# Attention on eight cores: scores of two key tiles in one PSUM tensor, one 128x2048 exponential per pair, and an earlier layer-norm apply in the tail

## The chip, the cores and the metric

One Trainium2 chip, eight cores. Every core runs the same program on its own sequence of 2048 tokens of width 1024. The metric is the device time of the slowest core, in microseconds (us), a median over runs. The engines are named as in the profile: PE (TensorE), PEld (its weight load), ACT (ScalarE), DVE (VectorE), POOL (GpSimd), SP (SyncE, which here only issues DMAs).

## What is computed

Causal attention with 16 heads of width 64 and rotary embedding, then a layer norm, then a mixture of experts (all 8 experts for every token, weighted by the top-2 router weights), then a second layer norm. The part that the larger half of the change touches:

```python
q = _apply_rope(q)
k = _apply_rope(k)
att = jnp.einsum('bhqd,bhkd->bhqk', q, k) * scale
att = jnp.where(causal[None, None], att, -jnp.inf)
att = jax.nn.softmax(att, axis=-1)
y = jnp.einsum('bhqk,bhkd->bhqd', att, v)
y = y.transpose(0, 2, 1, 3).reshape(Bx, Tx, C)
return jnp.einsum('btc,cd->btd', y, W_proj) + b_proj
...
x = _layernorm(x + attention(x))
x = _layernorm(x + moe(x))
```

## The kernel before

**Stages.** QKV projection (0 to 200 us of the profiled span), attention (200 to 676), output projection with the first layer norm and the router (676 to 1000), the experts (1000 to about 2367), and a tail with the second layer norm and the stores (to 2447).

**Attention, tiling.** The loop runs over 8 chunks `cch` of two heads (A and B), in each over 4 query blocks `Q` of 512 queries, and in each of those over `jmax = 4Q+4` key tiles `j` of 128 keys, 320 key tiles in all. The last four key tiles of a block lie on the causal diagonal: their width `w_` is 512, 384, 256 and 128 queries. The 4Q tiles before them are all 512 wide: 0, 4, 8 and 12 of them, 24 in a chunk.

**Attention, one key tile.** `emit_scores(j)` has PE write the scores of both heads (two matmuls, lines 635 and 641) to `psab0` or `psab1`, by `j % 2`: each is 128x1024 f32, head A in the first half and head B in the second. ACT then turns them into exponentials in one instruction (line 652, 128x1024 to bf16) in one of three buffers `attAB`. On the diagonal POOL multiplies 128x256 of it by the causal mask (line 660). `emit_av(j)` multiplies by the values, one matmul per head (lines 674 and 681), accumulating over j in `psy0` or `psy1`. After the block DVE copies `psy` out (line 699) and SP stores it.

**Attention, order.** Every engine runs its instructions in the order in which they are written out; waits are on semaphores. PE's order within a block is S(0), S(1), then for j from 2: AV(j-2), S(j); at the end AV(jmax-2), AV(jmax-1). S stands for the two score matmuls, AV for the two value matmuls. Both AV(j-2) and S(j) wait for the exponential of j-2 (and for its mask, on the diagonal), which is kept in `exp_tok[j % 2]`:

```python
E.w("pe", exp_tok[par], ...)        # in emit_scores(j), par = j % 2
E.w("act", tok_mm, t_cst, av_tok[ab])   # ab = j % 3, before the exponential
E.w("pe", exp_tok[par], tok_vones)  # in emit_av(j)
```

So while ACT works on one of `psab0` and `psab1`, PE may write the other. DVE meanwhile prepares the next chunk's q and k (`emit_rope`, lines 516 to 539), whose 128x2048 instructions stand on DVE among the copies of `psy`.

**Tail.** The last pair of the experts' stage is number 31 (expert 7, tokens 1536 to 2047). While it runs, `stage_stats(0)` and `stage_stats(1)` form the second norm's sums for the first two blocks of 512 tokens. Behind it stand, on PE, the 8 groups of `emit_down(31, m)` (8 matmuls each, line 1130), each followed on DVE by an add to `acc` (line 1140). A group must wait for the add of the group two before it, since there are two tensors `pd`. Then comes `stage_apply(0, ...)`: PE spreads two rows over 128 partitions (lines 246 and 248, in f32) and DVE does 16 instructions on `acc` (lines 255 and 258), with a store to `out` after every second one. `stage_apply(1)`, `stage_stats(2)` and `(3)` and `stage_apply(2)` and `(3)` follow.

Of the kernel before, what the change touches and what calls it, by code (L numbers as in the profile page):

```python
# [269 lines left out]
def build_nc():  # L270
# [41 lines left out]
    with ExitStack() as st:  # L312
# [57 lines left out]
        with ExitStack() as s12:  # L370
# [116 lines left out]
            with ExitStack() as s2:  # L487
                b2 = s2.enter_context
                kpadB = b2(nc.sbuf_tensor("kpadB", [128, 8 * T], BF16))
                attAB = [b2(nc.sbuf_tensor(f"attAB{i}", [128, 1024], BF16))  # L490
                         for i in range(3)]
                ytst = [b2(nc.sbuf_tensor(f"ytst{i}", [65, 1024], BF16))
                        for i in range(2)]
                pe_end = E.bar()
# [45 lines left out]
                                 "dve")  # L540
                    return (tok_z, tok_t2), tok_z

                with nc.psum_tensor("psab0", [128, 1024], F32) as psab0, \
                     nc.psum_tensor("psab1", [128, 1024], F32) as psab1, \
                     nc.psum_tensor("psy0", [128, 1024], F32) as psy0, \
                     nc.psum_tensor("psy1", [128, 1024], F32) as psy1:
                    psAB = [psab0, psab1]
# [56 lines left out]
                    av_tok = [None, None, None]  # L604
                    evac_tok = [None, None]
                    spill_tok = [None, None]
                    qi = 0
                    for cch in range(8):
# [3 lines left out]
                        for Q in range(4):  # L612
                            if Q == 2 and cch + 1 < 8:
                                rope_prev[(cch + 1) % 2], rope_q[cch + 1] = \
                                    emit_rope(cch + 1, rope_prev)
                                rope_prev[(cch + 9) % 2], rope_k[cch + 1] = \
                                    emit_rope(cch + 9, rope_prev)
                            tq0 = Q * 512
                            jmax = 4 * Q + 4
                            qp = qi % 2  # L620

                            def jslice(j):
                                tqs = max(tq0, 128 * j)
                                return tqs, tq0 + 512 - tqs

                            def emit_scores(j):
                                par = j % 2
                                ab = j % 3
# [6 lines left out]
                                mA = pe.matmul(  # L635
                                    psAB[par][:, 0:w_],
                                    qkraw[:, kcol + 128 * j:kcol + 128 * j + 128],
                                    qkraw[:, qcol + tqs:qcol + tq0 + 512],
                                    start=True, stop=True)
                                E.tk(mA, "pe")  # L640
                                mB = pe.matmul(  # L641
                                    psAB[par][:, 512:512 + w_],
                                    kpadB[:, cch * T + 128 * j:cch * T + 128 * j + 128],
                                    qkraw[:, qcol + tqs:qcol + tq0 + 512],
                                    start=True, stop=True)
                                tok_mm = E.tk(mB, "pe")
                                E.w("act", tok_mm, t_cst, av_tok[ab])
                                src3 = psAB[par][:].rearrange(
                                    "p (b t) -> p b t", t=512)[:, :, 0:w_]
                                dst3 = attAB[ab][:].rearrange(  # L650
                                    "p (b t) -> p b t", t=512)[:, :, 0:w_]
# [4 lines left out]
                                if 128 * j >= tq0:  # L656
                                    E.w("pool", tok_e, t_cm)
                                    mdst = attAB[ab][:].rearrange(
                                        "p (b t) -> p b t", t=512)[:, :, 0:128]
                                    mi = nc.gpsimd.tensor_tensor(  # L660
                                        mdst, mdst,
                                        cmask[:].unsqueeze(1)
                                        .broadcast_to((128, 2, 128)), ALU.mult)
                                    tok_e = E.tk(mi, "pool")
                                exp_tok[par] = tok_e

                            def emit_av(j):
                                par = j % 2
                                ab = j % 3
# [4 lines left out]
                                aA = pe.matmul(  # L674
                                    psy[qp][0:65, tqs - tq0:512],
                                    vaug[:, j * 1056 + hA * 66:
                                         j * 1056 + hA * 66 + 65],
                                    attAB[ab][:, 0:w_],
                                    start=(j == 0), stop=(j == jmax - 1))
                                E.tk(aA, "pe")  # L680
                                aB = pe.matmul(  # L681
                                    psy[qp][0:65, 512 + tqs - tq0:1024],
                                    vaug[:, j * 1056 + hB * 66:
                                         j * 1056 + hB * 66 + 65],
                                    attAB[ab][:, 512:512 + w_],
                                    start=(j == 0), stop=(j == jmax - 1))
                                av_tok[ab] = E.tk(aB, "pe")
# [362 lines left out]
        with ExitStack() as s5:  # L1050
# [55 lines left out]
            with nc.psum_tensor("pg0", [128, 512], F32) as pg0, \  # L1106
# [113 lines left out]
                for k, (e, tt) in enumerate(pairs):  # L1220
# [131 lines left out]
                    if e == NEXP - 1:  # L1352
# [51 lines left out]
```

How the kernel before makes its waits and increments, by code:

```python
    def tk(self, instr, key, step=1):  # L45
        self.cnt[key] += step
        instr.then_inc(self.sem[key], step)
        return (key, self.cnt[key])
# [1 line left out]
    def w(self, consumer, *tokens):  # L50
        eng = self.eng[consumer]
        for tok in tokens:
            if tok is None:
                continue
            key, val = tok
            ck = (consumer, key)
            if self.wcache.get(ck, 0) >= val:
                continue
            eng.wait_ge(self.sem[key], val)
            self.wcache[ck] = val
# [9 lines left out]
    def dma(self, ch, out, in_):  # L70
        eng = self.dmaeng[ch]
        if self.cnt[ch]:
            ck = ("q" + ch, ch)
            if self.wcache.get(ck, 0) < self.cnt[ch]:
                eng.wait_ge(self.sem[ch], self.cnt[ch])
                self.wcache[ck] = self.cnt[ch]
        return self.tk(eng.dma_start(out=out, in_=in_), ch, 16)
```

## Time and profile before

| | |
|---|---|
| median of 3 runs | 2449.19 us (2448.74 to 2670.95) |
| profiled execution: its time | 2448.72 us |
| its span on the slowest core (core 1) | 2447.1 us |
| spans of the eight cores | 2433.3 to 2447.1 us, mean granted clock 0.905 to 0.908 |
| busy, share of the span | PE 84%, ACT 38%, DVE 38%, POOL 7% |
| attention stage | 476 us of it |

The span runs from the first to the last instruction on a core. The granted clock is 1.00 at TensorE's 2.4 GHz and 0.50 at 1.2 GHz. A busy PE is not PE at its peak: a matmul's row gives the time from its start to its modelled end, which overlaps with the next matmul. Rows of a timeline that say x2 are two instructions merged.

### The profile page before, as it was taken

What the parts mean: (1) busy time and instruction counts of PE and PEld (TensorE: products, weight loads), DVE (VectorE), ACT (ScalarE), POOL (GpSimd) and SP (SyncE); (2) the same over time, 40 slices, a digit from 0 to 9 for tenths busy, and PEclk for the clock granted to TensorE, in tenths of its full rate; (3) what the DMA queues carried; (4) which work ended last, traced back from release to release, by engine and by line L of the source; (5) the groups of instructions that cost most, each with busy time, mean ns of one, the idle gap of its engine ahead of it and who ended that gap; (6) DMA issues with size and microseconds to landing.
All of it is one profiled execution on the core that took longest, in us unless ns stands there. A gap on an engine that the chain in (4) does not pass through costs nothing.

```text
span 2447.1 us, 27189 instructions; the slowest of 8 cores (2433.3 to 2447.1 us)
## 1 busy us (share of the span) xinstructions
PE 2066.5 (84%) x8806; PEld 867.0 (35%) x8806; DVE 931.3 (38%) x1981; ACT 940.3 (38%) x1336; POOL 160.9 (7%) x247
## 2 busy tenths in 40 slices
PE   7995777777746753999999999999999999999993
PEld 2442222222212211443443443443444444444431
DVE  2116322222025531444444444444444444444437
ACT  2223666666624511332332332332333333333540
POOL 1001121111110100000000000000000000000110
PEclk9997888887867876998998999998999999999996
DMA  6200111111054015201301301301202113001003
GB/s 154 49 7 22 27 27 27 29 26 27 9 146 116 18 36 172 69 18 35 121 18 35 121 18 35 121 18 48 108 26 100 49 35 121 24 30 52 18 1 138
DMA packets 71728, 137.45 MB, mean 56 GB/s; under 512 B 5708, under 2 KB 56269, under 8 KB 66982
## 3 DMA queue, kind: packets, MB, share of 16 engines
q1 hardware_dynamic: 59412, 83.95, 11.3%
q0 software_dynamic: 9632, 47.04, 6.1%
q10 hardware_dynamic: 2546, 4.72, 0.5%
q8 instruction: 74, 1.21, 0.2%
q14 instruction: 64, 0.52, 0.1%
HBM read 115.76 MB, written 16.84 MB: 54 GB/s over the span
## 4 chain that ended last, share of the span: by engine, by line
PE 74%; ACT 8%; DVE 7%; issue 4%; DMA 4%; POOL 2%; DVEq 0%; ACTq 0%; SPq 0%; POOLq 0%
PE pg L1283 19%; PE pu L1291 18%; PE pd L1130 17%; ACT attAB L652 6%; PE pq L443 3%; PE pp L866 3%; PE psy L674 3%; PE pv L464 2%; POOL attAB L660 2%; DVE acc L258 2%; PE psab L641 2%; PE psab L635 2%; PE psy L681 2%; DVE acc L255 2%; DMA wqk<-wqk 1%
## 5 line engine op out<-in xcount | busy, mean ns | idle before, releaser
L1304 ACT ACTIVATE sgt<-pg,gubs_s 128x512 bf16<-128x512 f32 x256 | 175.9, 687 | 952.8 <-PE pu L1291 952.8
L1283 PE MATMUL pg<-x1sl,wg 128*128 128x512 bf16 x2048 | 497.0, 387 | 23.4 <-DMA x1sl<-x_d 20.1
L1291 PE MATMUL pu<-x1sl,wg 128*128 128x512 bf16 x2048 | 489.6, 382 | 0.0
L1130 PE MATMUL pd<-as,wd 128*128 128x512 bf16 x2048 | 485.7, 381 | 3.7 <-DVE acc L1140 3.1
L652 ACT ACTIVATE attAB<-psab,consts_s 128x1024 bf16<-128x1024 f32 (+1 forms) x320 | 302.5, 984 | 193.4 <-PE psab L641 191.7
L1319 DVE TENSOR_SCALAR gct<-gct 128x512 bf16<-128x512 bf16 x256 | 75.3, 294 | 780.9 <-ACT uct L1312 780.9
L1283 PEld LDWEIGHTS pg<-x1sl,wg 128*128 128x128 bf16 x2048 | 202.2, 99 | 276.4 <-issue 42.6
L1291 PEld LDWEIGHTS pu<-x1sl,wg 128*128 128x128 bf16 x2048 | 202.3, 99 | 248.4 <-issue 12.0
L1130 PEld LDWEIGHTS pd<-as,wd 128*128 128x128 bf16 x2048 | 200.8, 98 | 248.3 <-issue 9.0
L674 PE MATMUL psy<-attAB,vaug 128*65 128x512 bf16 (+1 forms) x320 | 126.3, 395 | 139.9 <-POOL attAB L660 87.7
L1140 DVE TENSOR_TENSOR acc<-acc,pd 128x512 f32<-128x512 f32 x256 | 174.2, 681 | 9.6 <-PE pd L1130 9.6
L1312 ACT ACTIVATE uct<-pu,gub_s 128x512 bf16<-128x512 f32 x256 | 176.1, 688 | 0.0
L1308 ACT ACTIVATE gct<-pg,gub_s 128x512 bf16<-128x512 f32 x256 | 174.3, 681 | 0.0
L699 DVE CAST ytst<-psy 65x1024 bf16<-65x1024 f32 x32 | 38.9, 1218 | 263.8 <-PE psy L681 204.3
L635 PE MATMUL psab<-qkraw 128*128 128x512 bf16 (+1 forms) x320 | 129.4, 404 | 7.6 <-DVE qkraw L585 7.6
L674 PEld LDWEIGHTS psy<-attAB,vaug 128*65 128x65 bf16 x320 | 37.8, 118 | 265.8 <-issue 264.6
L641 PE MATMUL psab<-qkraw,kpadB 128*128 128x512 bf16 (+1 forms) x320 | 129.1, 403 | 0.0
L681 PE MATMUL psy<-attAB,vaug 128*65 128x512 bf16 (+1 forms) x320 | 126.6, 396 | 0.0
L660 POOL TENSOR_TENSOR attAB<-attAB,cmask_s 128x256 bf16<-128x256 bf16 x128 | 92.9, 735 | 472.2 <-ACT attAB L652 469.9
L1337 DVE TENSOR_TENSOR as<-gct,uct 128x512 bf16<-128x512 bf16 x256 | 108.9, 425 | 26.8 <-DVE uct L1329 0.4
L443 PE MATMUL pq<-xsl,wqk 128*128 128x512 bf16 x512 | 114.0, 386 | 5.3 <-DMA wqk<-wqk 5.3
L1326 DVE TENSOR_TENSOR gct<-gct,sgt 128x512 bf16<-128x512 bf16 x256 | 107.2, 419 | 0.5 <-DVE uct L1322 0.5
(152 smaller groups left out, 1275.5 us busy)
## 6 DMA issues: line engine op xcount, KB each, us to landing
x1sl<-x_d SPq DMA_DIRECT2D x30, 1024.0 KB
wg<-wg SPq DMA_DIRECT2D x8, 2048.0 KB
wg<-wg POOLq DMA_DIRECT2D x8, 2048.0 KB, 19.4
wd<-wd POOLq DMA_DIRECT2D x14, 1024.0 KB, 6.1
out<-acc SPq DMA_DIRECT2D x29, 256.0 KB, 2.1
qswp<-qkraw SPq DMA_DIRECT2D x56, 128.0 KB
ys_d<-ytst SPq DMA_DIRECT2D x64, 65.0 KB
xsl<-x_t POOLq DMA_DIRECT2D x4, 1024.0 KB, 11.1
```

The costliest lines, as they stand in the source:

```text
L443: mm_last = pe.matmul(pq[mp][:, 0:512], wqk16[:, (m * NCH + c) * 128:(m * NCH + c + 1) * 128], xsl[par][:, c * 512:(c + 1) * 512], start=( ...
L635: mA = pe.matmul(psAB[par][:, 0:w_], qkraw[:, kcol + 128 * j:kcol + 128 * j + 128], qkraw[:, qcol + tqs:qcol + tq0 + 512], start=True, sto ...
L641: mB = pe.matmul(psAB[par][:, 512:512 + w_], kpadB[:, cch * T + 128 * j:cch * T + 128 * j + 128], qkraw[:, qcol + tqs:qcol + tq0 + 512], s ...
L652: eAB = act.activation(dst3, src3, AF.Exp, bias=consts[:, 0:1], scale=0.125)
L674: aA = pe.matmul(psy[qp][0:65, tqs - tq0:512], vaug[:, j * 1056 + hA * 66: j * 1056 + hA * 66 + 65], attAB[ab][:, 0:w_], start=(j == 0), s ...
L681: aB = pe.matmul(psy[qp][0:65, 512 + tqs - tq0:1024], vaug[:, j * 1056 + hB * 66: j * 1056 + hB * 66 + 65], attAB[ab][:, 512:512 + w_], st ...
L1130: mmd = pe.matmul(pd[dp][:, 0:512], wdb[:, (m2_ * NCH + hc_) * 128:(m2_ * NCH + hc_ + 1) * 128], asb[tp_][:, hc_ * 512:(hc_ + 1) * 512], s ...
L1283: mmg = pe.matmul(pg[hp][:, 0:512], wgb[ep][:, (hc * NCH + c) * 128:(hc * NCH + c + 1) * 128], x1sl[k % 2][:, c * 512:(c + 1) * 512], star ...
L1291: mmu = pe.matmul(pu[hp][:, 0:512], wgb[ep][:, ((hc + 8) * NCH + c) * 128: ((hc + 8) * NCH + c + 1) * 128], x1sl[k % 2][:, c * 512:(c + 1) ...
L1304: tok_sg = E.tk(act.activation(sg_t[hp][:], pg[hp][:], AF.Sigmoid, bias=gubs[:, bg:bg + 1], scale=1.702), "act")
L1308: tok_rg = E.tk(act.activation(gc_t[hp][:], pg[hp][:], AF.Relu, bias=gub7[:, bg:bg + 1], scale=1.0), "act")
L1312: tok_ru = E.tk(act.activation(uc_t[hp][:], pu[hp][:], AF.Relu, bias=gub7[:, bu:bu + 1], scale=1.0), "act")
```

## The change

The four banks of score PSUM become one tensor `psabx` (128x2048), and three `attAB` buffers (128x1024) become two `attX` (128x2048). Key tiles off the diagonal are taken in pairs: four score matmuls (`emit_scores2` twice, to the two halves of `psabx`), then one exponential over all 2048 columns (`emit_exp`). The four tiles on the diagonal are taken singly, as before, in the half `j % 2`. The exponential of a pair is the token of both halves, `exp_tok[0]` and `exp_tok[1]`. The AVs of a unit (a pair or a single tile) are written out behind the scores and the exponential of the next unit. In the tail, `stage_apply(0)` moves ahead of the eight groups of `emit_down(31, m)`, behind `stage_stats(1)`. All matmuls and masks stay, in number and shape.

```diff
-                attAB = [b2(nc.sbuf_tensor(f"attAB{i}", [128, 1024], BF16))
-                         for i in range(3)]
+                attX = [b2(nc.sbuf_tensor(f"attX{i}", [128, 2048], BF16))
+                        for i in range(2)]
...
-                with nc.psum_tensor("psab0", [128, 1024], F32) as psab0, \
-                     nc.psum_tensor("psab1", [128, 1024], F32) as psab1, \
+                with nc.psum_tensor("psabx", [128, 2048], F32) as psabx, \
...
-                            def emit_scores(j):
+                            def emit_scores2(j):
                                 par = j % 2
+                                base = par * 1024
...
                                 E.w("pe", exp_tok[par],
...
+                                    psabx[:, base:base + w_],
...
+                                    psabx[:, base + 512:base + 512 + w_],
...
+                                return E.tk(mB, "pe")
+
+                            def emit_exp(js, tok_mm):
+                                slot = em_ct[0] % 2
+                                em_ct[0] += 1
+                                E.w("act", tok_mm, t_cst,
+                                    av_last.get(em_ct[0] - 3))
+                                if len(js) == 2:
+                                    eAB = act.activation(attX[slot][:],
+                                                         psabx[:], AF.Exp,
+                                                         bias=consts[:, 0:1],
+                                                         scale=0.125)
+                                    tok_e = E.tk(eAB, "act")
+                                    for j in js:
+                                        jslot[j] = (slot, (j % 2) * 1024)
+                                    exp_tok[0] = tok_e
+                                    exp_tok[1] = tok_e
+                                    return
...
-                            emit_scores(0)
-                            emit_scores(1)
-                            for j in range(2, jmax):
-                                emit_av(j - 2)
-                                emit_scores(j)
-                            emit_av(jmax - 2)
-                            emit_av(jmax - 1)
-                            t_av = av_tok[(jmax - 1) % 3]
+                            emis = ([(j, j + 1) for j in range(0, 4 * Q, 2)]
+                                    + [(j,) for j in range(4 * Q, jmax)])
+                            for e_, js in enumerate(emis):
+                                tok_mm = None
+                                for j in js:
+                                    tok_mm = emit_scores2(j)
+                                emit_exp(js, tok_mm)
+                                if e_ >= 1:
+                                    for j in emis[e_ - 1]:
+                                        av_last[em_ct[0] - 2] = emit_av2(j)
+                            for j in emis[-1]:
+                                av_last[em_ct[0] - 1] = emit_av2(j)
+                            t_av = av_last[em_ct[0] - 1]
...
                             stage_stats(1, pg0[:], pg1[:], *swi31)
+                            stage_apply(0, pcw[:, 0:512], pcw[:, 512:1024])
                         E.mode(("mm", "k128", "bf16"))
                 for m2_ in range(NCH):
                     emit_down(len(pairs) - 1, m2_)
-                stage_apply(0, pcw[:, 0:512], pcw[:, 512:1024])
                 stage_casts(3)
```

## Rows read from the trace of the kernel before

**Rows 1.** The page: granted clock of PE, tenths, 40 slices of 61 us.

```profile
PEclk9997888887867876998998999998999999999996
```

**Rows 2.** Windows by stage: length, busy us of each engine (instructions), clock, DMA share, GB/s.

```profile
200.00:676.50 476.50, 336.11 (x1280) 121.71 (x1277) 137.23 (x115) 302.51 (x320) 92.90 (x128) 0.83 0.10 25
...
2350.00:2447.10 97.10, 52.70 (x174) 19.55 (x172) 59.05 (x99) 22.08 (x33) 7.24 (x12) 0.71 0.23 87
```

**Rows 3.** Waits from 200 to 676 us: who waited for whom, us, times, longest.

```profile
ACT attAB L652 <- PE psab L641: 191.7, 184, 21.7
...
PE psy L674 <- POOL attAB L660: 87.7, 96, 2.0
...
PE psy L674 <- ACT attAB L652: 42.8, 96, 1.0
```

**Rows 4.** Groups by shape, 200 to 676.5 us: busy us, mean ns | idle before.

```profile
L652 ACT ACTIVATE attAB<-psab,consts_s 128x1024 bf16<-128x1024 f32 x224 | 240.2, 1112 | 149.9 <-PE psab L641 148.4 <-PE psy L674 1.1
L635 PE MATMUL psab<-qkraw 128*128 128x512 bf16 x224 | 101.0, 451 | 7.6 <-DVE qkraw L585 7.6
...
L652 ACT ACTIVATE attAB<-psab,consts_s 128x512 bf16<-128x512 f32 x32 | 22.0, 687 | 37.5 <-PE psab L641 37.5
L652 ACT ACTIVATE attAB<-psab,consts_s 128x256 bf16<-128x256 f32 x32 | 15.1, 471 | 4.5 <-PE psab L641 4.4
```

**Rows 5.** Timeline, chunk 3, Q = 2: start us, us, instruction [idle before <-releaser].

```profile
404.02 0.38 PE L635 MATMUL psab<-qkraw 128*128 128x512 bf16 x1
404.24 0.38 PE L641 MATMUL psab<-qkraw,kpadB 128*128 128x512 bf16 x1
...
404.71 2.12 ACT L652 ACTIVATE attAB<-psab,consts_s 128x1024 bf16<-128x1024 f32 x2 [1.75 <-PE psab L641]
...
406.08 0.38 PE L674 MATMUL psy<-attAB,vaug 128*65 128x512 bf16 x1 [1.03 <-ACT attAB L652]
...
407.20 2.12 ACT L652 ACTIVATE attAB<-psab,consts_s 128x1024 bf16<-128x1024 f32 x2 [0.37 <-PE psab L641]
...
408.46 0.38 PE L674 MATMUL psy<-attAB,vaug 128*65 128x512 bf16 x1 [0.46 <-ACT attAB L652]
...
409.58 2.12 ACT L652 ACTIVATE attAB<-psab,consts_s 128x1024 bf16<-128x1024 f32 x2 [0.26 <-PE psab L641]
```

**Rows 6.** Timeline, chunk 3, Q = 1.

```profile
392.21 0.63 PE L641 MATMUL psab<-qkraw,kpadB 128*128 128x512 bf16 x1
...
392.94 2.12 ACT L652 ACTIVATE attAB<-psab,consts_s 128x1024 bf16<-128x1024 f32 x2 [2.30 <-PE psab L641]
...
395.13 0.63 PE L635 MATMUL psab<-qkraw 128*128 128x512 bf16 x1
395.56 0.63 PE L641 MATMUL psab<-qkraw,kpadB 128*128 128x512 bf16 x1
```

**Rows 7.** Windows over the stretches of rows 5 and 6, columns as in rows 2.

```profile
404.70:420.90 16.20, 10.79 (x50) 3.89 (x48) 6.97 (x6) 11.54 (x12) 3.49 (x4) 1.00 0.31 73
...
383.50:396.80 13.30, 10.13 (x30) 3.75 (x31) 2.44 (x2) 5.70 (x7) 3.09 (x5) 0.50 0.08 21
```

**Rows 8.** Timeline, chunk 0, start of Q = 2.

```profile
215.74 12.01 DVE L598 MEMSET kpadB<- 64x14336 bf16 x1 [3.04 <-issue]
...
228.97 0.61 PE L674 MATMUL psy<-attAB,vaug 128*65 128x512 bf16 x1 [8.61 <-DVE ytst L699]
```

**Rows 9.** Timeline of the tail, PE and DVE.

```profile
2373.58 1.27 DVE L1140 TENSOR_TENSOR acc<-acc,pd 128x512 f32<-128x512 f32 x2
2374.40 13.39 PE L1130 MATMUL pd<-as,wd 128*128 128x512 bf16 x48 [3.09 <-DVE acc L1140]
...
2387.90 0.69 DVE L1140 TENSOR_TENSOR acc<-acc,pd 128x512 f32<-128x512 f32 x1 [1.04 <-PE pd L1130]
...
2389.98 0.69 DVE L255 TENSOR_TENSOR acc<-acc,pcw 128x512 f32<-128x512 f32 x1 [1.39 <-PE pcw L248]
...
2401.10 0.68 DVE L255 TENSOR_TENSOR acc<-acc,pu 128x512 f32<-128x512 f32 x1
```

More of the change, by code:

```diff
@@ L541, in emit_rope @@
                     return (tok_z, tok_t2), tok_z
-                with nc.psum_tensor("psab0", [128, 1024], F32) as psab0, \
-                     nc.psum_tensor("psab1", [128, 1024], F32) as psab1, \
+                with nc.psum_tensor("psabx", [128, 2048], F32) as psabx, \
                      nc.psum_tensor("psy0", [128, 1024], F32) as psy0, \
                      nc.psum_tensor("psy1", [128, 1024], F32) as psy1:
-                    psAB = [psab0, psab1]
                     psy = [psy0, psy1]
@@ L603, in build_nc @@
                     exp_tok = [None, None]
-                    av_tok = [None, None, None]
+                    em_ct = [0]
+                    av_last = {}
+                    jslot = {}
                     evac_tok = [None, None]
@@ L624, in jslice @@
                                 return tqs, tq0 + 512 - tqs
-                            def emit_scores(j):
+                            def emit_scores2(j):
                                 par = j % 2
-                                ab = j % 3
+                                base = par * 1024
                                 tqs, w_ = jslice(j)
@@ L635, in emit_scores @@
                                 mA = pe.matmul(
-                                    psAB[par][:, 0:w_],
+                                    psabx[:, base:base + w_],
                                     qkraw[:, kcol + 128 * j:kcol + 128 * j + 128],
@@ L641, in emit_scores @@
                                 mB = pe.matmul(
-                                    psAB[par][:, 512:512 + w_],
-                                    kpadB[:, cch * T + 128 * j:cch * T + 128 * j + 128],
+                                    psabx[:, base + 512:base + 512 + w_],
+                                    kpadB[:, cch * T + 128 * j:
+                                          cch * T + 128 * j + 128],
                                     qkraw[:, qcol + tqs:qcol + tq0 + 512],
                                     start=True, stop=True)
-                                tok_mm = E.tk(mB, "pe")
@@ L647, in emit_scores @@
[L647 to L651, printed above, removed]
+                                return E.tk(mB, "pe")
[15 more added lines that the diff above has]
+                                    return
+                                j = js[0]
+                                par = j % 2
+                                base = par * 1024
+                                tqs, w_ = jslice(j)
+                                src3 = (psabx[:, base:base + 1024]
+                                        .rearrange("p (b t) -> p b t", t=512)
+                                        [:, :, 0:w_])
+                                dst3 = (attX[slot][:, base:base + 1024]
+                                        .rearrange("p (b t) -> p b t", t=512)
+                                        [:, :, 0:w_])
@@ L655, in emit_scores, with emit_av2 @@
                                 tok_e = E.tk(eAB, "act")
[L656 to L664, printed above, removed]
+                                E.w("pool", tok_e, t_cm)
+                                mdst = (attX[slot][:, base:base + 1024]
+                                        .rearrange("p (b t) -> p b t", t=512)
+                                        [:, :, 0:128])
+                                mi = nc.gpsimd.tensor_tensor(
+                                    mdst, mdst,
+                                    cmask[:].unsqueeze(1)
+                                    .broadcast_to((128, 2, 128)), ALU.mult)
+                                tok_e = E.tk(mi, "pool")
+                                jslot[j] = (slot, base)
                                 exp_tok[par] = tok_e
-                            def emit_av(j):
+                            def emit_av2(j):
                                 par = j % 2
-                                ab = j % 3
+                                slot, base = jslot[j]
                                 tqs, w_ = jslice(j)
@@ L677, in emit_av @@
                                          j * 1056 + hA * 66 + 65],
-                                    attAB[ab][:, 0:w_],
+                                    attX[slot][:, base:base + w_],
                                     start=(j == 0), stop=(j == jmax - 1))
@@ L684, in emit_av @@
                                          j * 1056 + hB * 66 + 65],
-                                    attAB[ab][:, 512:512 + w_],
+                                    attX[slot][:, base + 512:base + 512 + w_],
                                     start=(j == 0), stop=(j == jmax - 1))
-                                av_tok[ab] = E.tk(aB, "pe")
-                            emit_scores(0)
-                            emit_scores(1)
-                            for j in range(2, jmax):
-                                emit_av(j - 2)
-                                emit_scores(j)
-                            emit_av(jmax - 2)
-                            emit_av(jmax - 1)
-                            t_av = av_tok[(jmax - 1) % 3]
+                                return E.tk(aB, "pe")
+                            emis = ([(j, j + 1) for j in range(0, 4 * Q, 2)]
[11 more added lines that the diff above has]
+                            t_av = av_last[em_ct[0] - 1]
                             sp = qi % 2
```

## The prediction, made before the changed kernel ran

> **What bounds the kernel now.** The page comes first: the clock string [rows 1] shows PE at full clock in the projection and the experts, and between 0.6 and 0.9 in slices 4 to 11, where attention lies. The windows by stage put a size on it: attention takes 476.5 us, PE has matmuls in flight for 336 of them, ACT works for 303, and the granted clock is 0.83 [rows 2]. No engine fills the stage, so the next thing to read is who waits. ACT waits 192 us for scores from PE, PE waits 88 us for the mask on POOL and 43 us for the exponential [rows 3]: a ring of three engines, each of which in turn ends the others' wait.
>
> The timeline shows how tight the ring is away from the diagonal. At full clock (1.00 in the first row of [rows 7]) ACT starts two exponentials at 407.20 and the next two at 409.58: 2.38 us for two key tiles, of which 2.12 are work and 0.26 a wait [rows 5]. ACT sets the pace there, because PE writes one of `psab0` and `psab1` while ACT reads the other. At half clock (0.50 in the second row of [rows 7]) matmuls of 512 columns start 0.43 us apart (395.13 to 395.56 [rows 6]). Two key tiles have eight, 3.42 us, more than ACT's 2.12, so there PE sets the pace. How many tiles run at half clock follows from the groups: a 512-wide score matmul takes 0.38 us at full [rows 5] and 0.63 at half clock [rows 6], the mean of 224 is 0.451 [rows 4], so (451-380)/(630-380) = 28% ran at half. Of the 12 pairs of tiles off the diagonal in a chunk that makes 3.4, and the pairs of a chunk cost 3.4 x 3.42 + 8.6 x 2.38 = 32.1 us.
>
> **The change, part by part: the pairs.** There are 12 x 8 = 96. After the change the scores of pair e+1 go to both halves of the one tensor, and both halves wait for the exponential of pair e, whole. ACT in turn cannot begin on e+1 before all four score matmuls are done. Only the AVs of pair e-1 are left to overlap with the exponential. The cycle is therefore a chain, and its links are in the rows:
>
> - Four score matmuls: at full clock starts 0.21 us apart and 0.38 for the last (404.02 and 404.24 [rows 5]): 3 x 0.213 + 0.38 = 1.02 us. At half clock 3 x 0.427 + 0.63 = 1.91 [rows 6].
> - From the last score to ACT: 404.24 + 0.38 = 404.62 to 404.71, 0.09 us [rows 5]; at half clock 392.84 to 392.94, 0.10 [rows 6].
> - The exponential over 2048 columns is in no row. From 256 to 1024 columns the mean grows from 471 to 1112 ns, 0.835 ns a column, and 687 at 512 lies on the line [rows 4]. The line gives 1112 + 1024 x 0.835 = 1.97 us. From above two separate ones bound it, 2 x 1.11 = 2.22 us. From below nothing in the rows speaks for less than the line. I take the line, as three shapes lie on it.
> - From the end of an exponential to PE: 407.20 + 1.11 = 408.31 to 408.46, 0.15 us; at a block's start 405.82 to 406.08, 0.26 [rows 5]. I take 0.15 and keep 0.26 as the upper end.
>
> The sum is 1.02 + 0.09 + 1.97 + 0.15 = 3.23 us at full clock against 2.38, and 1.91 + 0.10 + 1.97 + 0.15 = 4.13 at half against 3.42. The four AVs between (0.85 and 1.71 us) fit beneath the exponential in both cases and cost nothing; without that cover they would add those figures.
>
> **How much of it at half clock.** Away from the diagonal PE stays busy enough in rows 5 to keep the full clock. The clock falls behind a diagonal, where PE waits for masks, and returns some way into the next pairs: through the end of one block and all of Q = 0 into Q = 1 it was 0.50 [rows 7]. After the change the thin stretch behind each diagonal grows. A block now starts with four score matmuls and then waits for a whole 1.97 us exponential with no AV to do; before, PE waited 1.03 us [rows 5]. I therefore take the first two pairs of each of the blocks Q = 1, 2 and 3 at half clock, 6 of 12 in a chunk instead of 3.4. That is my choice from the direction of the change; no row measures it. The pairs of a chunk then cost 6 x 4.13 + 6 x 3.23 = 44.2 us, 12.1 more than 32.1, and 8 chunks 97 us more. With 3.4 pairs at half it would be 3.4 x 4.13 + 8.6 x 3.23 = 41.8, so +78 us. With all 12 it would be 49.6, so +140 us.
>
> A bubble between PE's groups is also what the Trainium skill warns of: the page "TensorE: Matmul & The Clock Gate", section "A second HAM failure mode: psum-queue depth-cycling", says that a kernel that cycles through PSUM and so idles PE briefly between groups of matmuls had its clock go up and down. This trace agrees for the kernel before (0.83 over the stage [rows 2]); it does not show what a bubble in every pair does.
>
> **The diagonal.** The order of PE from the second diagonal tile on is as before. Ahead of it stand now four AVs instead of two between S(d0) and S(d1). S(d0) takes 0.43 of issue, four AVs 0.85, S(d1) of 384 columns about 0.49 to its end, 0.09 to ACT: E(d1) starts 1.86 us after S(d0), against 0.68 for E(d0), so 1.18 apart, where ACT alone needs about 1.0. That is 0.16 us more on 24 diagonals, 4 us. The 88 us of mask waits stay.
>
> **The first chunk.** In chunk 0 PE waits 8.61 us at the first AV of Q = 2, since the copy of `psy` stands behind a 12 us memset on DVE [rows 8]. What Q = 1's two pairs and the first of Q = 2 lose there disappears in this wait: about 4 us of the 97.
>
> **Waits of ACT on the two `attX`.** The exponential of unit n waits for the AVs of n-2, which stand on PE ahead of the scores of n, and it waits for those anyway. Cost nothing, with no other cover needed. The number of stores, ropes and DMAs is unchanged, and SP's and POOL's queues are not passed by anything in this stage.
>
> **The tail.** Before, DVE does the add for the last down group at 2387.90, `stage_apply(0)` from 2389.98 and `stage_apply(1)` from 2401.10, so `stage_apply(0)` takes 11.1 us [rows 9]. After the change its 16 instructions stand on DVE ahead of the eight adds. PE does its two rows' broadcast (2.1 us, from 2387.89 to 2389.98 before) and two down groups, and then waits for the first two adds. These ended at 2374.85 and now end 11.1 us later. The remaining six groups (13.39 us, of which some at half clock already behind a 3.09 us wait) and their adds shift by the same 11.1. Then `stage_apply(1)` can begin after the same 1.39 us for its own broadcast, at 2387.90 + 11.1 + 2.08 = 2401.1, exactly when it began before. Eight stores are issued 16 us earlier on SP, among no others of that time; the last stores come after `stage_apply(3)`, which does not move. I take 0. It could lose up to 2 us if the longer wait of PE (12 us for 3.09) keeps more of the six groups at half clock. A gain is excluded as long as the down groups wait for those adds.
>
> **The sum.** 97 + 4 - 4 + 0 = +97 us on the profiled execution's own 2448.7 us (its span is 2447.1, 1.6 less, and the median of the runs 2449.2): 2546 us, 4.0% slower.
>
> **The rivals.**
>
> - *The clock behaves as before* (3.4 pairs of 12 at half). For: Q = 2 of chunk 3 kept 1.00 through pairs and diagonal [rows 7]. Against: the longer bubble at the start of each block. +78 us: 2527.
> - *The clock stays at half through the pairs.* PE has eight matmuls in 3.23 us instead of 2.38, so less to do per time. For: the clock fell wherever PE thinned out. Against: at half clock the same eight fill 3.4 of 4.13 us, more than on the diagonals. +140, and the diagonals at half clock some 20 more: 2609.
> - *The wide exponential costs as much as two*, 2.22 us, or PE resumes after 0.26: 0.25 x 96 = 24 or 0.11 x 96 = 11 us more: 2570 or 2557.
> - *Faster.* ACT is the pace-maker at full clock, and the change takes one fixed part per pair off it, 2.12 - 1.97 = 0.15 us x 96 = 14 us: 2434. This is what comes out if the scores of e+1 can be written while the exponential of e runs, as before. It decides only if the wait of the scores ends before the exponential does, and in the new code both halves carry its token. So it hinges on a wait that the code has, and the price of that wait, about 1.0 us per pair, is seven times the gain. The Trainium skill speaks for this rival: "Advanced Engine Details and Errata", section "The Read-Write Bubble", says that ScalarE has a bubble at each instruction's start that larger tiles spread out, and that one instruction may read several PSUM banks. The trace agrees that there is such a part (0.26 us by the line through rows 4).
> - *Within 2%.* The same with part of the wait hidden: the cycle at full clock would have to stay under 2.9 us, which leaves 0.8 us for the scores and both hand-overs where the rows give 1.26.
>
> **Chances.** As forecast 0.60, clock as before 0.18, clock at half through the pairs 0.08, dearer exponential or hand-over 0.09, within 2% 0.04, faster 0.01. Two per cent, 49 us, is about what a measurement of this kernel can tell from no change. The range from 2518 to 2585 takes in the forecast, the clock as before and the dearer exponential. It leaves out the half-clock case and the last two. Faster 0.01, within 2% 0.04, slower 0.95.
>
> **What the profile after would show.** The attention stage ends near 773 us instead of 676, and the stages behind it keep their lengths. The wide exponential: 96 of them at a mean of 1.97 us. ACT's idle before it is about 1.3 us each at full clock, ended by PE's scores, and PE waits about 1.1 us before each pair of scores for ACT. ACT's busy time in the stage falls by some 24 us, from 2 x 1.11 to 1.97 for each pair. The clock over the stage is near 0.75. In the tail the eight adds of the last pair start about 11 us later and `stage_apply(1)` at the same distance from the end. Wrong would be: scores that start while the exponential of the pair before still runs; a pair's cycle below 3 us; a clock near 0.5 or 0.95 in the pairs; an end of the tail that moves by more than 3 us against the start of the last pair.

## The result and the profile after

The changed kernel takes 2761.7 us (median) against 2449.6 us, a ratio of 1.128 with a 95% interval of 1.127 to 1.129. It is 12.8% or 312 us slower, three times the 97 us of the prediction and far outside its range. The profiled execution has a span of 2761.1 us on its slowest core. The granted clock of the eight cores is 0.829 to 0.833, where it was 0.905 to 0.908. In some executions the cores of one die ran at a lower granted clock than the others; every ratio and interval here leaves these out (the median before is 2448.7 us without them), and of experiment e8 that leaves one.

The clock string of the page shows where the time went. Attention now fills slices 4 to 14 of 69 us each, at 0.5 to 0.6:

```profile
PEclk9995555566655557877999999999999999999996
```

The window over the attention stage says the same (columns as in [rows 2]). The last copy of `psy` starts at 992.4 us; before it started at 676.2. These 316 us are the whole loss; the spans differ by 314.

```profile
200.00:993.00 793.00, 451.75 (x1280) 154.80 (x1280) 135.10 (x117) 288.00 (x224) 85.13 (x128) 0.59 0.06 15
```

ACT does less work than in [rows 2] (288 us for 303), as forecast, though by 15 us and not by 24. Its waits have grown. From the waits of the stage:

```profile
ACT attX L655 <- PE psabx L641: 298.1, 96, 4.1
ACT attX L675 <- PE psabx L641: 222.7, 101, 21.7
PE psy L698 <- ACT attX L655: 161.9, 72, 2.5
...
PE psy L698 <- POOL attX L683: 123.9, 93, 2.8
```

ACT waits 521 us for scores in place of 192 [rows 3]. The third line is the telling one. PE's AVs (line 698) wait 162 us for the wide exponential, 72 times at about 2.2 us each, although AV(e-1) needs only the exponential of a unit that ended long ago. Two groups by shape, to set beside [rows 4]:

```profile
L655 ACT ACTIVATE attX<-psabx,consts_s 128x2048 bf16<-128x2048 f32 x96 | 188.8, 1967 | 298.1 <-PE psabx L641 298.1
...
L635 PE MATMUL psabx<-qkraw 128*128 128x512 bf16 x224 | 136.8, 611 | 60.9 <-ACT attX L655 53.3 <-DVE qkraw L583 7.6
```

The wide exponential takes 1.967 us, as the line through [rows 4] gave. The mean score matmul went from 451 to 611 ns: (611-380)/(630-380) = 92% of them ran at half clock, where 28% had.

The timeline of chunk 3, Q = 3, lets the order be read directly (the window 560 to 589 has a clock of 0.62; the score matmul of 571.73 is slow again 1.4 us after an AV at full clock):

```profile
562.32 1.97 ACT L655 ACTIVATE attX<-psabx,consts_s 128x2048 bf16<-128x2048 f32 x1 [2.11 <-PE psabx L641]
564.54 0.61 PE L698 MATMUL psy<-attX,vaug 128*65 128x512 bf16 x1 [2.32 <-ACT attX L655]
...
566.22 0.63 PE L635 MATMUL psabx<-qkraw 128*128 128x512 bf16 x1
...
567.50 0.63 PE L641 MATMUL psabx<-qkraw,kpadB 128*128 128x512 bf16 x1
568.23 1.97 ACT L655 ACTIVATE attX<-psabx,consts_s 128x2048 bf16<-128x2048 f32 x1 [3.95 <-PE psabx L641]
570.34 0.38 PE L698 MATMUL psy<-attX,vaug 128*65 128x512 bf16 x1 [2.21 <-ACT attX L655]
...
571.73 0.63 PE L635 MATMUL psabx<-qkraw 128*128 128x512 bf16 x1
```

PE and ACT do not overlap. The exponential ends at 564.29, then come the four AVs, then the four scores, then the next exponential, 5.91 us after the last. The four AVs that should have lain beneath the exponential stand behind it, and PE has nothing to do for 2.2 us in each pair.

### The profile page after: what moved, and what is told of

Read it like the earlier page. It is cut to its first block, busy times and chain, and to the rows that moved or that the text cites. A ratio compares the mean times of both kernels' runs of the same rounds, so it can differ in the third digit from the quotient of the medians.

```text
span 2761.1 us, 26902 instructions; the slowest of 8 cores (2750.2 to 2761.1 us)
## 1 busy us (share of the span) xinstructions
PE 2179.4 (79%) x8806; PEld 899.2 (33%) x8806; DVE 928.2 (34%) x1981; ACT 925.5 (34%) x1240; POOL 153.3 (6%) x247
## 4 chain that ended last, share of the span: by engine, by line
PE 73%; ACT 11%; DVE 5%; DMA 4%; issue 4%; POOL 2%; ACTq 0%; DVEq 0%; SPq 0%; POOLq 0%
PE pg L1313 16%; PE pu L1321 16%; PE pd L1160 16%; ACT attX L655 7%; PE psy L698 4%; PE psabx L635 4%; PE psabx L641 4%; PE psy L705 3%; PE pq L443 3%; ACT attX L675 3%; PE pp L896 2%; POOL attX L683 2%; PE pv L464 2%; DVE acc L258 2%; DVE acc L255 1%
## 5 line engine op out<-in xcount | busy, mean ns | idle before, releaser
L698 PE MATMUL psy<-attX,vaug 128*65 128x512 bf16 (+1 forms) x320 | 156.3, 488 | 286.9 <-ACT attX L655 161.9
L655 ACT ACTIVATE attX<-psabx,consts_s 128x2048 bf16<-128x2048 f32 x96 | 188.8, 1967 | 298.1 <-PE psabx L641 298.1
L635 PE MATMUL psabx<-qkraw 128*128 128x512 bf16 (+1 forms) x320 | 170.4, 533 | 60.9 <-ACT attX L655 53.3
L698 PEld LDWEIGHTS psy<-attX,vaug 128*65 128x65 bf16 x320 | 44.2, 138 | 421.8 <-issue 417.9
L675 ACT ACTIVATE attX<-psabx,consts_s 128x1024 bf16<-128x1024 f32 (+3 forms) x128 | 99.2, 792 | 225.1 <-PE psabx L641 222.7
L641 PE MATMUL psabx<-qkraw,kpadB 128*128 128x512 bf16 (+1 forms) x320 | 172.5, 539 | 0.0
L705 PE MATMUL psy<-attX,vaug 128*65 128x512 bf16 (+1 forms) x320 | 159.4, 498 | 0.0
L683 POOL TENSOR_TENSOR attX<-attX,cmask_s 128x256 bf16<-128x256 bf16 x128 | 85.1, 671 | 795.2 <-ACT attX L675 793.9
```

Of the source, the lines that this page charges most:

```text
L635: mA = pe.matmul(psabx[:, base:base + w_], qkraw[:, kcol + 128 * j:kcol + 128 * j + 128], qkraw[:, qcol + tqs:qcol + tq0 + 512], start=Tru ...
L641: mB = pe.matmul(psabx[:, base + 512:base + 512 + w_], kpadB[:, cch * T + 128 * j: cch * T + 128 * j + 128], qkraw[:, qcol + tqs:qcol + tq ...
L655: eAB = act.activation(attX[slot][:], psabx[:], AF.Exp, bias=consts[:, 0:1], scale=0.125)
L675: eAB = act.activation(dst3, src3, AF.Exp, bias=consts[:, 0:1], scale=0.125)
L698: aA = pe.matmul(psy[qp][0:65, tqs - tq0:512], vaug[:, j * 1056 + hA * 66: j * 1056 + hA * 66 + 65], attX[slot][:, base:base + w_], start= ...
L705: aB = pe.matmul(psy[qp][0:65, 512 + tqs - tq0:1024], vaug[:, j * 1056 + hB * 66: j * 1056 + hB * 66 + 65], attX[slot][:, base + 512:base ...
```

## Why the AVs wait: a token read after it was overwritten

The prediction read the waits of the scores and took those of the AVs for the same as before. They are not. A token stands for the instruction whose end is waited for. `emit_av2(j)` waits for `exp_tok[j % 2]` as it stands when that line of Python runs:

```python
for j in js:
    tok_mm = emit_scores2(j)
emit_exp(js, tok_mm)
if e_ >= 1:
    for j in emis[e_ - 1]:
        av_last[em_ct[0] - 2] = emit_av2(j)
```

`emit_exp` for unit e has by then set `exp_tok[0] = exp_tok[1]` to its own token, so the AVs of unit e-1 wait for the exponential of e. Before, AV(j-2) was written out ahead of the scores and the exponential of j, and the entry still held the token of j-2. Waiting too long is no error in the values, so only the time shows it. On the diagonal the same happens once in each block of Q = 1, 2 and 3, 24 times in all. The AV of the last pair's even tile waits for the mask of the first diagonal tile, and the scores of the second diagonal tile stand behind it on PE:

```profile
588.40 1.11 ACT L675 ACTIVATE attX<-psabx,consts_s 128x1024 bf16<-128x1024 f32 x1 [2.98 <-PE psabx L641]
589.66 0.67 POOL L683 TENSOR_TENSOR attX<-attX,cmask_s 128x256 bf16<-128x256 bf16 x1 [33.76 <-ACT attX L675]
590.47 0.38 PE L698 MATMUL psy<-attX,vaug 128*65 128x512 bf16 x1 [2.16 <-POOL attX L683]
...
591.33 0.33 PE L635 MATMUL psabx<-qkraw 128*128 128x384 bf16 x1
```

The exponential of the second diagonal tile follows at 591.91, 3.5 us after the first.

This was theory W, the late wait, before any experiment. The rivals were C, that the one score tensor alone thins PE's work so far that the clock stays at half, and V, that something else makes the value matmuls slow.

## The experiments

**e1: each AV waits for its own tile's token.**

```diff
+                    jtok = {}
...
                                     for j in js:
                                         jslot[j] = (slot, (j % 2) * 1024)
+                                        jtok[j] = tok_e
...
                                 exp_tok[par] = tok_e
+                                jtok[j] = tok_e
...
-                                E.w("pe", exp_tok[par], tok_vones)
+                                E.w("pe", jtok[j], tok_vones)
```

> The changed kernel with one difference: each value matmul pair AV(j) waits for the token of its own key tile's exponential (or mask), kept when it is emitted, and no longer for exp_tok[j % 2], which the next unit has overwritten by then. Theory W (the late wait): most of the 312 us comes from AV(e-1) waiting for the exponential of unit e, so that the scores, the exponential and the AVs of every pair stand in one row. With the wait mended the pair's cycle is the 3.23 us at full and 4.13 us at half clock of the prediction, the AVs lie beneath the exponential, and the time is 2520 to 2570 us. Rival C (the clock): the one score tensor alone starves PE, the clock stays at 0.5 in the pairs, and the AV wait is incidental: cycle 4.13 us throughout, 2600 to 2640 us. Rival V (neither; value matmuls are slower for some other reason): above 2700 us.

Measured: 2539.6 us, ratio to the kernel before 1.036 (1.028 to 1.045), so 222 of the 312 us are gone with one wait. The rest, 93 us over the 2446.8 us that the kernel before took beside it, is what the prediction had priced at 97; by the interval it is 68 to 111 us. The chain has the links of the prediction, in a stretch whose clock is 1.00:

```profile
473.06 0.38 PE L636 MATMUL psabx<-qkraw 128*128 128x512 bf16 x1 [1.28 <-ACT attX L656]
...
473.92 0.38 PE L700 MATMUL psy<-attX,vaug 128*65 128x512 bf16 x1
...
474.18 1.97 ACT L656 ACTIVATE attX<-psabx,consts_s 128x2048 bf16<-128x2048 f32 x1 [1.26 <-PE psabx L642]
...
477.41 1.97 ACT L656 ACTIVATE attX<-psabx,consts_s 128x2048 bf16<-128x2048 f32 x1 [1.27 <-PE psabx L642]
```

The AVs start at 473.92 and lie beneath the exponential, and the cycle is 3.23 us. At half clock it is 4.07 (exponentials at 498.25 and 502.32) for the forecast 4.13. The mean 512-wide score matmul is 487 ns, so 43% ran at half clock; the prediction took half of the pairs. Rivals C and V fall: the clock did not stay down, and 2539.6 us is far below the 2700 of V.

```profile
200.00:770.00 570.00, 349.99 (x1280) 132.75 (x1278) 139.01 (x116) 289.42 (x224) 101.09 (x128) 0.79 0.08 21
```

**e4: the late wait alone, in the kernel before.** Two score tensors, narrow exponentials, three buffers, as before:

```diff
                             for j in range(2, jmax):
-                                emit_av(j - 2)
-                                emit_scores(j)
+                                if j < 4 * Q:
+                                    emit_scores(j)
+                                    emit_av(j - 2)
+                                else:
+                                    emit_av(j - 2)
+                                    emit_scores(j)
```

> The kernel before (two score tensors, 128x1024 exponentials, three attAB) with only the AV wait made late: off the diagonal scores and exponential of j are emitted first and AV(j-2) behind them, so that it waits for exp_tok[j % 2], by then the exponential of j. Theory W: the late wait alone, without any merging of PSUM or exponentials, puts scores, exponential and AVs of each tile in one row: 0.59 + 0.09 + 1.11 + 0.15 + 0.43 = 2.4 us a tile at full and about 3.2 at half clock, instead of 1.19 and 1.71, on some 150 tiles: 2640 to 2750 us. Rival (the loss comes from the merged tensor or the wide exponential): 2450 to 2500 us.

Measured: ratio 1.119 (1.108 to 1.129); the three executions behind it took 2725 to 2760 us, 2737 in the middle, so they spread more than those of the other kernels. The late wait, here of single tiles, does this with nothing merged, and the clock over the stage falls to 0.61. A wide exponential is not needed for the damage.

```profile
200.00:987.50 787.50, 485.86 (x1373) 154.44 (x1370) 144.85 (x145) 313.14 (x324) 85.03 (x128) 0.61 0.06 15
```

**e8: the late wait in the pairs only.** e1 with the wait of the changed kernel put back for the AVs of all pairs but a block's last:

```diff
-                                E.w("pe", jtok[j], tok_vones)
+                                E.w("pe", jtok[j] if j >= 4 * Q - 2
+                                    else exp_tok[j % 2], tok_vones)
```

> e1 with the late wait put back for all pairs but a block's last: AV of the last pair before the diagonal and AVs on the diagonal wait for their own token, those of earlier pairs for exp_tok[j % 2] as in the changed kernel. It splits the 222 us between e1 and the changed kernel. In the trace of after the last pair's AVs wait for the first diagonal tile's mask, and the scores of the second diagonal tile stand behind them: its exponential starts 3.5 us after the first one's, where it was 1.0 before, 24 times, so the diagonals should give back about 60 us and some more through the clock: 2680 to 2705 us. If the late wait costs only in the pairs, it stays at 2755 or more.

Measured: 2688.4 us, from a single execution. So about 73 of the 222 us come from the 24 starts of a diagonal and 149 from the pairs. This split has no interval, but the traces bear it out. The 72 waits of AVs for a wide exponential stand in e8 as they did in the changed kernel, and e1 has none of them:

```profile
PE psy L701 <- ACT attX L656: 161.8, 72, 2.5
```

One can also add up two kinds of stretch: off the diagonal, from the start of a block's first exponential to that of its first diagonal one, and on the diagonal, from there to the end of the block's last. In the mean of the eight cores the changed kernel spends 482 us off and 214 on the diagonal, e8 488 and 149, e1 328 and 146. What is left of the 73 us lies between the blocks. The second diagonal exponential now follows 1.67 us after the first:

```profile
554.48 1.11 ACT L677 ACTIVATE attX<-psabx,consts_s 128x1024 bf16<-128x1024 f32 x1 [2.98 <-PE psabx L642]
556.15 0.90 ACT L677 ACTIVATE attX<-psabx,consts_s 128x768 bf16<-128x768 f32 x1 [0.55 <-PE psabx L642]
```

**e5: matmuls that do nothing, to keep PE at work.** The changed kernel, late wait included, with four zero-weight matmuls behind the scores of 48 of the 96 pairs (`zw` is a 128x65 tensor of zeros):

```diff
                                 emit_exp(js, tok_mm)
+                                if e_ >= 2 and len(js) == 2:
+                                    for zi in range(4):
+                                        zt = pe.matmul(
+                                            psy[qp][0:65, (zi % 2) * 512:
+                                                    (zi % 2) * 512 + 512],
+                                            zw[:], qkraw[:, qcol + tq0:
+                                                         qcol + tq0 + 512],
+                                            start=False, stop=False)
```

> The changed kernel, late wait and all, with four more 512-column matmuls with zero weights behind the scores of each pair from a block's third unit on (they add zero to psy). They lie beneath the exponential, on which PE waits anyway, so they take no time of their own and only keep PE at work: 48 of the 96 pairs have them. This tells the clock's share of the 312 us from the wait's. If the waits alone set the time, nothing changes (2755 to 2765 us). If the clock falls because PE waits too long in each pair, the clock of those pairs goes up to 1.0, their cycle goes from 5.2 us (the mean of blocks Q = 3 in the trace of after) to 4.1 to 4.3, and the time falls by 40 to 60 us, to 2700 to 2725.

Measured: 2693.1 us, ratio 1.101 (1.098 to 1.103), 69 us less than the changed kernel with more work on PE, a little beyond the forecast. In the stretch 540 to 554 us the clock is 1.00, and over the stage it is 0.72 where the changed kernel has 0.59:

```profile
542.99 1.97 ACT L657 ACTIVATE attX<-psabx,consts_s 128x2048 bf16<-128x2048 f32 x1 [2.13 <-PE psabx L643]
547.09 1.97 ACT L657 ACTIVATE attX<-psabx,consts_s 128x2048 bf16<-128x2048 f32 x1 [2.13 <-PE psabx L643]
...
540.00:554.00 14.00, 8.96 (x40) 4.02 (x41) 0.00 (x0) 6.76 (x4) 0.00 (x0) 1.00 0.00 0
```

The cycle of 4.10 us is the wait without the clock: 3.23 plus the four AVs' 0.85 is 4.08. In the changed kernel the four cycles from the exponential at 562.32 to that at 583.45 give a mean of 5.28. So where the late wait acts at full clock it costs 0.9 us a pair, and the lower clock that goes with it costs 1.2 more in this block, 5.28 less 4.10. Over all 48 pairs the 69 us make 1.4 each.

**e2: the tail alone.** The kernel before with only `stage_apply(0)` moved:

```diff
                             stage_stats(1, pg0[:], pg1[:], *swi31)
+                            stage_apply(0, pcw[:, 0:512], pcw[:, 512:1024])
...
-                stage_apply(0, pcw[:, 0:512], pcw[:, 512:1024])
                 stage_casts(3)
```

> The kernel before with only stage_apply(0) moved ahead of the last eight down groups. By the trace of after, the first statistics instruction on DVE to the start of stage_apply(1) takes 33.1 us instead of 33.4, so 2449 us within 2 us and no measurable change. Were the tail part of the 312 us, the time would be above 2455.

Measured: 2447.0 us, ratio 0.999 (0.997 to 1.001). No change. The trace of the changed kernel shows why:

```profile
2687.91 0.67 DVE L255 TENSOR_TENSOR acc<-acc,pcw 128x512 f32<-128x512 f32 x1
...
2699.01 1.28 DVE L1170 TENSOR_TENSOR acc<-acc,pd 128x512 f32<-128x512 f32 x2
...
2715.10 0.69 DVE L255 TENSOR_TENSOR acc<-acc,pu 128x512 f32<-128x512 f32 x1 [1.48 <-PE pu L248]
```

DVE does `stage_apply(0)` first and the adds 11.1 us later, and reaches `stage_apply(1)` 27.2 us from the start of this stretch. Before it was 2373.58 to 2401.10, 27.5 us [rows 9].

**e3: the wide exponential split again.** e1 with two 128x1024 exponentials for each pair, each freeing its own half of `psabx`:

```diff
-                                    eAB = act.activation(attX[slot][:],
-                                                         psabx[:], AF.Exp,
-                                                         bias=consts[:, 0:1],
-                                                         scale=0.125)
...
-                                    exp_tok[0] = tok_e
-                                    exp_tok[1] = tok_e
+                                    for j, tmm in zip(js, tok_mm):
+                                        hb = (j % 2) * 1024
+                                        E.w("act", tmm)
+                                        eAB = act.activation(
+                                            attX[slot][:, hb:hb + 1024],
+                                            psabx[:, hb:hb + 1024], AF.Exp,
+                                            bias=consts[:, 0:1], scale=0.125)
+                                        exp_tok[j % 2] = tok_e
```

> e1 with the 128x2048 exponential split again into two of 128x1024, each with its own token for its own half of psabx and for its AVs; units, order of PE and buffers stay those of the changed kernel. It tells what the wide exponential (one token for both halves) costs once the AV wait is right. If that token is the cost, the scores of j wait only for the exponential of j-2 again and the time returns to 2440 to 2470 us. If the order in units of two tiles (four scores, then four AVs) is what costs, it stays near e1.

Measured: 2418.1 us, ratio 0.987 (0.982 to 0.992). The wide exponential, one token for both halves, thus costs 121 us against this version. The split version shortens two waits, that of the scores for the exponential and that of the exponential for all four scores; no run tells their shares. That the result would lie below the kernel before was not expected. The timeline shows ACT without a wait over eight exponentials, where [rows 5] has 0.26 us after every second one:

```profile
413.39 8.38 ACT L660 ACTIVATE attX<-psabx,consts_s 128x1024 bf16<-128x1024 f32 x8 [0.81 <-PE psabx L642]
```

In this version the scores of a unit stand ahead of the AVs of the one before; in the kernel before it is AV(j-2) and then S(j).

**e6: that order in the kernel before,** with the scores waiting for the exponential only and the AVs for their own exponential or mask:

```diff
-                                E.w("pe", exp_tok[par],
+                                E.w("pe", free_tok[par],
...
-                                E.w("pe", exp_tok[par], tok_vones)
+                                E.w("pe", rdy_tok[j], tok_vones)
...
-                                emit_av(j - 2)
                                 emit_scores(j)
+                                emit_av(j - 2)
```

> The kernel before (two score tensors, 128x1024 exponentials) with the one thing that e3 suggests brought the gain over the kernel before: the scores of j are emitted ahead of AV(j-2), with separate tokens, the scores waiting only for the exponential that frees their PSUM and AV for its own exponential or mask. ACT then has its next scores ready when it finishes: its 0.26 us wait per pair at full clock goes (25 us on 96 pairs), and on the diagonals the scores no longer wait for POOL. If the order is what gave e3 its 29 us, this gives 2395 to 2420 us. If e3 gained from anything in the merged tensors, this stays at 2440 to 2450.

Measured: 2376.5 us, ratio 0.971 (0.969 to 0.973), more than forecast. The clock over attention rises to 0.90, which the forecast had left out. Two things changed here, the order and the scores' wait, and no run has one without the other. The stretches as in e8 give a hint: e6 spends 213 us off the diagonal and 113 on it, the kernel before 258 and 143. In e3 the scores come first too, but on the diagonal they still wait for the masks, and there it is 227 and 147. So the gain on the diagonal probably comes with the split wait.

**e7: the lead carried across block ends.** e6 with all 320 tiles in one list, so that S(0) and S(1) of the next block stand ahead of this block's last two AVs, and `emit_rope` behind the copy of block Q = 1:

```diff
+                    emit_scores(0)
+                    emit_scores(1)
+                    for n in range(2, len(flat)):
+                        emit_scores(n)
+                        emit_av(n - 2)
+                    emit_av(len(flat) - 2)
+                    emit_av(len(flat) - 1)
```

> e6 with the two-tile lead carried across the ends of blocks and chunks: S(0) and S(1) of the next block stand ahead of the last two AVs of this one, and the rotary work of the next chunk is emitted on DVE behind the copy of block Q = 1. The wait at each block's end (mask, AV, then scores, then exponential, about 2 us of ACT idle at 32 block ends) should close, and the clock should fall less often: 2330 to 2370 us. If the diagonals stay bound by the chain exponential, mask, AV, it gains less than 15 us over e6.

Measured: 2321.2 us, ratio 0.948 (0.946 to 0.950), below the forecast's lower end. This is the fastest version here. The attention stage of each, first e6, then e7:

```profile
200.00:602.50 402.50, 314.16 (x1279) 114.13 (x1277) 137.84 (x114) 290.75 (x320) 100.34 (x128) 0.90 0.12 29
```

```profile
200.00:551.50 351.50, 285.51 (x1280) 110.56 (x1278) 139.82 (x116) 290.73 (x320) 104.02 (x128) 0.97 0.13 33
```

ACT is busy for 291 of 352 us, 83% where it was 63% [rows 2]. PE is at full clock nearly throughout, with the same matmuls.

## Why the prediction was wrong, point by point

- **What bounds the kernel now** held. The ring PE, ACT, POOL was the limit, and e6 and e7 took 71 and then 55 us out of it by touching only its waits and their order.
- **The pairs' chain** held link by link in e1: 3.23 us at full clock as forecast, 4.07 for 4.13 at half, 1.967 us for the wide exponential. The nearness of 93 to 97 us is no cancelling of errors elsewhere. Against the kernel before, in the mean of the eight cores, e1's stretches off the diagonal grew by 70 us and those between two blocks, where a block's first four scores lie, by 18, together 88 for the 93 of the pairs less the first chunk; those on the diagonal grew by 3 for 4. The half-clock share in it was a choice without a row, and that it came near (43% for 50%) is in part luck.
- **Small terms.** PE waits 1.34 us before a pair's scores in e1 (127.4 us in 95 waits), not 1.1. ACT's work fell by 15 us and not by 24, since two narrow exponentials back to back take 2.12 us and not 2 x 1.11. The 8.61 us wait in the first chunk [rows 8] is 2.8 us in e1, so something did disappear there, as forecast.
- **"The four AVs between ... fit beneath the exponential in both cases and cost nothing"** is the step that failed. They cannot lie there, because their wait names the exponential they should lie beneath. The prediction named the price of the lost cover, 0.85 and 1.71 us, and did not ask who could take the cover away. With it the cycle is 4.08 and 5.84 us; the traces show 4.10 (e5) and 5.91.
- **The same step on the diagonal.** "The order of PE from the second diagonal tile on is as before" is true, but the AVs ahead of it wait for the first mask. Priced at 4 us in all, this place cost about 73 more (e8).
- **The clock** in the forecast's own situation (e1) came near: 43% of the 512-wide tiles at half for the 50% of pairs assumed. In the changed kernel it was 92%. The wait alone was mended in e1, so the lower clock came with the late wait. The rival "the clock stays at half through the pairs" named an effect that came true, with a wrong cause and, at +140 us, with the AVs still hidden; it gave 2609 us.
- **Faster, and within 2%**, failed for the reason given: the scores never start before the exponential ends. The fixed part that the wide instruction saves is real, 2.12 to 1.97 us a pair, and was worth nothing while ACT waited.
- **The tail** held: 0 us, by e2 and by the trace. The waits on the two `attX` held nearly: ACT waits for AVs once, 2.1 us, in the changed kernel, and 4.7 us in three waits in e1, where the prediction had none.

In sum: 93 us from the shared score tensor and its one token (forecast 97), 149 from the late wait in the pairs and 73 from the late wait at the diagonals. These are successive differences of measured times, so they add up by their making, to 315 us; the measured 312 is taken against the kernel before in another set of executions, 2449.6 us where e1 had 2446.8.

## What to carry to other kernels

When a change reorders emission in a kernel with tokens kept in variables, follow every wait to the value that its variable holds at that line, not to the name; a wait that has become too late gives right values and shows only as idle time whose releaser is a newer instruction than the data needs. Where the working says "hidden beneath X, costs nothing", ask which token the hidden work waits for. Before widening instructions to save their fixed parts, look at whether their engine waits: here the order of PE's work, one wait split in two and the lead carried across block ends gave 5% together (e7), and the wide exponential cost 121 us against two narrow ones (e3).

## What the runs showed of the hardware beyond the expected

- TensorE's clock more than doubled the price of the wait: beside 0.9 us a pair of waiting stood 1.2 us of slower matmuls. Within one block the clock went up and down (matmuls of 0.63, 0.38 and again 0.63 us within a few microseconds of each other, mean 0.62 from 560 to 589 us).
- Matmuls with all-zero weights were enough to bring the clock up: with four more of them in a pair it was 1.00 from 540 to 554 us, and the kernel was 69 us faster for doing more. The Trainium skill, "TensorE: Matmul & The Clock Gate", section "A second HAM failure mode: psum-queue depth-cycling", describes such going up and down when PE idles between groups. The trace of the changed kernel agrees (0.62 from 560 to 589 us, with pauses of 2.2 us). In e1, with pauses of 1.3 us in a cycle of 3.23, the clock was 1.00 from 471 to 483 us.
- An ACTIVATE over all 2048 f32 columns of `psabx` took 1967 ns in all 96 cases, on the line of the narrower ones [rows 4].
